# Taking 48 products of zeros out from in front of the attention scores of two groups

**Profile.** One profiled execution on the slowest core, in us unless ns is written; L12 is line 12 of the kernel. 1 busy time (PEld: TensorE's weight loads), 2 busy tenths in 40 slices (PEclk: granted clock), 3 DMA queues, 4 the chain that ended last, 5 costly groups with the idle time before them and its releaser, 6 DMA issues.

```text
span 714.8 us, 13027 instructions
## 1 busy us (share of the span) xinstructions
PE 559.8 (78%) x4219; PEld 410.8 (57%) x4232; DVE 468.6 (66%) x1267; ACT 388.4 (54%) x1405; POOL 248.5 (35%) x225
## 2 busy tenths in 40 slices
PE   3067655689984779987887389998887689997887
PEld 2024333356763456755765256776666568887676
DVE  5558998565668877876446779676664674444544
ACT  2156643499972356665656156763777456563221
POOL 0033321244441245642322036552222134553064
PEclk9688966799997899999989679999999899999799
DMA  9774369310037424214360023232111033232262
GB/s 281 174 249 158 101 189 247 95 31 17 3 104 172 98 82 136 76 60 142 110 118 16 1 75 104 76 105 59 32 31 30 0 95 117 79 112 62 61 193 55
DMA packets 67954, 70.48 MB, mean 99 GB/s; under 512 B 3632, under 2 KB 50992, under 8 KB 67888
## 3 DMA queue, kind: packets, MB, share of 16 engines
q1 hardware_dynamic: 67600, 68.86, 34.4%
q10 hardware_dynamic: 288, 0.79, 0.4%
HBM read 53.84 MB, written 15.79 MB: 97 GB/s over the span
## 4 chain that ended last, share of the span: by engine, by line
PE 43%; DVE 25%; ACT 10%; issue 7%; POOL 6%; DMA 6%; DVEq 1%; SPq 1%; another core or an unknown queue 0%; POOLq 0%; ACTq 0%
PE bank L892 7%; PE bank L677 6%; PE bank L668 5%; PE bank L670 4%; PE bank L669 4%; ACT b_p L923 4%; PE bank L765 4%; ACT a_p L923 3%; POOL b_p L1059 3%; PE bank L784 3%; PE bank L794 2%; DMA w_slot<-chunks_in_parts 2%; PE bank L714 2%; DVE a_nm L1240 2%; PE bank L733 2%
## 5 line engine op out<-in xcount | busy, mean ns | idle before, releaser
L923 ACT ACTIVATE a_p<-bank,a_nm 128x128 f32<-128x128 f32 x256 | 91.0, 375 | 65.8 <-DVE a_nm L1240 65.3
L1059 POOL TENSOR_TENSOR b_p<-b_p,b_sum 128x512 f32<-128x512 f32 x64 | 66.3, 1042 | 161.9 <-DVE b_sum L1218 161.8
L1080 POOL TENSOR_TENSOR work<-work 128x512 f32<-128x512 f32 x64 | 82.3, 1293 | 98.4 <-DMA work<-combine_rows 50.5
L923 ACT ACTIVATE b_p<-bank,b_nm 128x128 f32<-128x128 f32 x256 | 90.6, 388 | 30.7 <-DVE b_nm L1244 30.6
L668 PE MATMUL bank<-b_t_hi,w_slot 128*128 128x512 f32 x160 | 75.8, 473 | 7.5 <-ACT b_p L923 4.1
L892 PE MATMUL bank<-downs,work 128*128 128x128 f32 x512 | 69.9, 280 | 3.1 <-POOL work L1080 3.1
L892 PEld LDWEIGHTS bank<-downs,work 128*128 128x128 f32 x512 | 63.6, 191 | 10.8 <-POOL work L1080 4.8
L1244 DVE TENSOR_REDUCE b_nm<-bank 128x4 f32<-128x512 f32 x64 | 42.0, 687 | 42.3 <-PE bank L765 41.7
L1240 DVE TENSOR_REDUCE a_nm<-bank 128x4 f32<-128x512 f32 x64 | 43.6, 681 | 35.5 <-PE bank L714 35.4
L1065 POOL TENSOR_TENSOR a_p<-a_p,a_sum 128x512 f32<-128x512 f32 x32 | 33.3, 1040 | 96.2 <-DVE a_sum L1218 87.8
L670 PE MATMUL bank<-b_t_hi,w_slot 128*128 128x512 f32 x160 | 65.5, 409 | 0.0
(11 more groups left out here) (193 smaller groups left out, 1227.8 us busy)
## 6 DMA issues: line engine op xcount, KB each, us to landing
w_slot<-chunks_in_parts SPq DMA_DIRECT2D x96, 256.0 KB, 4.8
work<-combine_rows SPq DMA_DIRECT2D x32, 256.0 KB, 5.4
chunks_in_parts<-w_slot SPq DMA_DIRECT2D x8, 768.0 KB, 4.4
k_st<-k_stacked SPq DMA_DIRECT2D x8, 512.0 KB, 6.9
q_st<-q_stacked SPq DMA_DIRECT2D x8, 512.0 KB, 7.1
qk<-chunks_dram SPq DMA_DIRECT2D x8, 384.0 KB, 6.7
k_stacked<-k SPq DMA_DIRECT2D x8, 384.0 KB, 3.3
q_stacked<-q SPq DMA_DIRECT2D x8, 384.0 KB, 4.5
```

The source lines that it names most:

```text
L923: last = nc.scalar.activation(p[:, n, :], src[:, of(n)], ACT.Exp, bias=nm[:, n:n + 1], accum_out=total[:, n:n + 1])
L1059: b_shared.on(nc.gpsimd.tensor_tensor(p[:, :, :], p[:, :, :], spread(b_sum[:, h % 4, :], P), ALU.mult))
L1080: b_mixed.on(nc.gpsimd.tensor_tensor(hf[n % 4], hf[n % 4], c_b[e % 2], ALU.mult))
```

**Timings so far.**

| | before |
|---|---|
| median of 3 runs | 718.98 us (718.15 to 720.59) |
| the profiled execution's own time | 716.73 us |
| span of the profiled execution | 714.8 us |
| TensorE matmul busy | 559.8 us (78%) |
| VectorE busy | 468.6 us (66%) |
| ScalarE busy | 388.4 us (54%) |
| GpSimd busy | 248.5 us (35%) |
| mean granted TensorE clock | 0.909 |
| chain that ended last | PE 43%, DVE 25%, ACT 10%, issue 7%, POOL 6%, DMA 6% |

**Task.**

```python
q = split_heads(layernorm(x) @ wq + bq)          # 16 heads of 8
k = split_heads(ctx @ wk + bk); v = split_heads(ctx @ wv + bv)
logits = einsum('bhqd,bhkd->bhqk', q, k) / sqrt(8)
logits += (1.0 - mask) * -1e9
attn = softmax(logits) * group_prob
out = einsum('bhqk,bhkd->bhqd', attn, v)
x = x + out @ wo + bo
...   # quantised FFN, second attention, mixture of experts
```

**Patch.** No products of zeros ahead of the scores.

The first group had two products of zeros in each of its 16 units, the second group one, the other two groups none. Each multiplies a 128x128 tile of zeros in bf16 with 512 columns of zeros. After the change no group has any; the order of all other instructions stays.

```diff
 CPR = 3
 ROUNDS = (C1 + NCH) // CPR
-IDLE_PRODUCTS = (2, 1, 0, 0)
+IDLE_PRODUCTS = (0, 0, 0, 0)
```

**Outcome.** New time over old: 0.9959, so close to no change.

| | before | after |
|---|---|---|
| median of 18 runs | 720.57 us (717.71 to 722.21) | 717.62 us (714.90 to 719.66) |
| ratio | | 0.9959, 95% interval 0.9945 to 0.9972 |
| profiled execution, span | 714.8 us | 712.8 us |
| TensorE matmul busy | 559.8 us | 555.4 us |

The kernel is faster by 0.41%, about 3.0 us (2.0 to 4.0 us by the interval). Taken out were 48 products; TensorE's busy time over the span fell by 4.4 us.

A forecast was written before the change was run, and what follows sets the result against it. VectorE was taken to bound the first group's attention, TensorE the second's. Some 4.5 us off the path less 3 us for the lower clock left about 1.5 us: 718.98 - 1.5, about 717.5 us, range 711 to 725 us.

The forecast's parts named there:

- 4.5 us that come off the path: Both groups: removed products on the path, 3.1 us in the second group, about 0.8 and perhaps 0.6 us in the first.
- in the second group's scores TensorE sets the pace: Second group's attention, about 136 to 200 us: TensorE, busy 19.94 of 20 us at full clock, sets the pace.
- 4.9% of 64 us, 3.1 us: Second group's chain: its 16 products hold this share, about 0.21 us each where TensorE is dense, and should come off.
- The start of the first group: Before the first scores: two products take 1.01 us; removal gives about 0.8 us, since nothing else can run there.
- scattered pieces: First group, beyond its start: removing the products gives perhaps 0.6 us more on the path.
- The price of the clock: First group: more time at half clock without zeros; much hides behind VectorE, but an estimated 3 us reach the path.
- The fall itself: First group: TensorE has about a third less to do without zeros, so more of the group runs at half clock.
- 3 us for a unit's scores, transposes and weighted sums at half the clock: First group, per unit: some 1.5 us of work at full clock would take 3 us, against 1.9 us with zeros.
- the second group did not start later: Strongest opposing case: half clock through the first group, second group gets its clock later, 724 us; slower by over 0.3%: 0.33.

**Why the prediction was right, and which of its terms were not.**

The forecast was 717.5 us, a small gain of 1.5 us left over from 4.5 us that come off the path and 3 us that a lower clock costs. The kernel took 717.62 us against 720.57 us before. The direction was right. That the time was met to 0.1 us is luck: the forecast started from 718.98 us, the median of three runs, where 18 runs gave 720.57 us, and the gain was 3.0 us (2.0 to 4.0 us) and not 1.5 us. The two errors cancelled, and inside the sum two terms were too large in opposite directions.

**The main cause: in the second group's scores TensorE sets the pace, and the products of zeros stood in its way.** That step was right. With only these 16 products taken out the kernel was 0.40% faster (0.19 to 0.61%), as much as with all 48 out (0.41%). With 16 more put in it was 0.59% slower (0.37 to 0.81%). The stretch from 128 to 200 us, which holds 14 of the 16, took 71.39 us before, 69.35 us after, 69.56 us with only the second group's products out, 73.98 us with them doubled, and 71.36 to 71.46 us in the three runs that left the second group alone.

**Its size was too large in that stretch.** The chain of waits before put 4.9% of 64 us, 3.1 us, on these products, and the prediction took that whole sum off the path. Measured were 2.04 us in the stretch from 128 to 200 us, 0.15 us for each of its 14 products; doubling them cost 2.59 us there, 0.18 us each. (The time of the whole kernel, 2.9 us faster with an interval of 1.4 to 4.4 us, is too coarse to tell 2 from 3.1 us.) A chain shows who was last, not how close the next one was. Here the next one was ScalarE: its exponentials of the second layer went from 8.8% to 26.2% of that stretch's chain, and to 25.2% with only the second group's products out, and ScalarE is now busy for 19.68 of 20 us from 180 to 200 us. That ScalarE is what kept the gain down is read from these chains; no run made ScalarE faster to show it.

**The start of the first group was right.** Two products ahead of the very first scores were priced at 0.8 us. The first maximum after the scores' start comes 0.85 us sooner in each of the three runs without these two. Before, where TensorE starts at 37.59 us, and after, where it starts with the mask:

```profile
39.68 0.69 DVE L1240 TENSOR_REDUCE a_nm<-bank 128x4 f32<-128x512 f32 x1 [9.91 <-PE bank L714]
```

```profile
37.66 0.59 PE L709 MATMUL bank<-neg,ident_b 128*128 128x512 bf16 x1 [12.63 <-DMA q_st<-q_stacked]
...
38.90 0.69 DVE L1240 TENSOR_REDUCE a_nm<-bank 128x4 f32<-128x512 f32 x1 [8.80 <-PE bank L714]
```

A further 0.6 us of scattered pieces that the prediction added does not appear: from the first score instruction to the maximum that stands at 128 us before, it took 90.89 us before, 90.69 us with all 32 products of the first group out, and 90.56 us with only the first eight out.

**The price of the clock was the term that failed most.** The fall itself came as foreseen: with the first group's zeros out the granted clock from 40 to 100 us went from 0.87 to 0.67, and scores that took 0.39 us took 0.60 us where the clock was at half. But the 3 us that this was to cost on the path were not there. Its size was off at the unit: the prediction had 3 us for a unit's scores, transposes and weighted sums at half the clock, against 1.9 us with the zeros before. One such unit, its mask included, took 2.67 us (46.62 to 49.29 us in that run), against 2.00 us with its zeros at full clock before: 0.7 us more and not 1.1 us. And the path was off, since TensorE's time was not on it. By the prediction's sum, 1.4 us gained and 3 us lost, the first group alone was to make the kernel 1.6 us slower; with its products alone taken out it was 1.7 us faster (0.1 to 3.3 us). In the trace of that run the lead of 0.85 us from the start still stood at 0.76 us at the group's last maximum, at 91 us. It shrank to 0.20 us by 128 us, after the last of the first group's scores; the run with only the second group's products out, which kept the first group's, lost as much there against before (0.53 us). So no price of the clock can be told from the scatter, and the second group did not start later: its first maximum stood at 128.38 us, and at 128.48 us before. VectorE, not TensorE, is the busiest engine there, as the window from 80 to 100 us before shows:

```profile
80.00:100.00 20.00, 12.22 (x107) 6.95 (x106) 18.70 (x65) 12.16 (x45) 7.72 (x9) 0.85 0.57 149
```

The chain of before from 40 to 100 us says the same; its first lines are ScalarE and VectorE, and the products of zeros (L707) are not among those shown:

```profile
by line: ACT a_p L923 17.0%; DVE a_g L1234 13.0%; DVE a_nm L1240 10.0%; issue 9.2%; DVE w_slot L1181 6.6%; DVE a_sum L1218 2.8%; DVE hid L1329 2.5%; DVE qx L1212 2.3%; DVE mh L1334 2.3%; DVE hid L1325 2.2%; DVE a_n L1202 1.8%; DVEq L1191 1.
```

TensorE's slower products fit in its own idle time, and full clock on an engine that does not set the pace brought nothing that these runs can measure. The Trainium skill, "TensorE: Matmul & The Clock Gate", section "What's actually happening", says that activity releases the throttle. The trace agrees (0.87 with the zeros, 0.67 without).

**What stays open** is the first group's share. Its zeros out alone gave 0.24% (0.02 to 0.46%), the first eight out alone 0.22% (-0.04 to 0.49%), the second group's alone 0.40%; the sum is above the 0.41% of the whole change, though within the intervals. Three profiled executions with the same first group took 90.89, 91.35 and 93.31 us from the first score instruction to the same maximum, so single traces cannot settle it. Timed directly the share is 0.1 to 3.3 us, and doubling the first group's products cost 0.07% (-0.26 to 0.40%).

**What to carry to other kernels.**

Filler work that keeps an engine's clock up costs time where that engine sets the pace (here 0.15 to 0.18 us a product), and bought nothing measurable where another engine did; look at the busy share of the stretch, and not of the whole span, before putting it in or taking it out. When a piece is taken off the chain of waits, look who stands next: the gain can end where the next engine, here by the chain ScalarE at 19.11 of 20 us, takes over. Where a clock rises and falls at other moments in each execution, one trace against one trace can mislead by nearly as much as such a change is worth: 2.4 us between two executions of the same first group, against a gain of 3.0 us.

**What was not expected of the hardware.**

The same part of the program met the clock's rise and fall at different moments in different executions, and took up to 1.8 us longer. With only the first group's zeros out, VectorE stood at 199.84 us where it stood at 199.87 us before, on the same code from there on. The windows from 236 us on, of before:

```profile
236.00:240.00 4.00, 2.87 (x16) 1.62 (x16) 2.88 (x10) 1.63 (x3) 0.00 (x0) 0.82 0.20 44
240.00:244.00 4.00, 2.69 (x15) 1.47 (x14) 3.88 (x7) 1.36 (x3) 1.55 (x2) 1.00 0.31 89
```

and with the first group's zeros out:

```profile
236.00:240.00 4.00, 2.87 (x10) 1.51 (x8) 2.71 (x9) 1.07 (x2) 0.00 (x0) 0.50 0.18 47
240.00:244.00 4.00, 4.00 (x20) 2.82 (x20) 2.23 (x4) 1.76 (x3) 1.28 (x1) 0.69 0.30 90
```

The clock came back later in the second one, and the maximum that stood at 246.72 us before came at 248.51 us. The changed kernel lost 1.84 us at the same place, from a lead of 2.13 us to one of 0.29 us. From the statistics at 200 us to that maximum all seven kernels have the same code, and it took 46.85 us before, 46.88 us with only the first eight products out, and 47.99 to 48.69 us in the other five, the one with the second group's products doubled among them (48.27 us). So the 1.84 us are not shown to be a cost of the change; before's own trace was one of the two short ones.

The Trainium skill, "TensorE: Matmul & The Clock Gate", section "What's actually happening", says that the number of slow products varies from run to run of one kernel. The traces agree: with the same first group, the products of zeros took 0.59 us a pair at 45 us in one execution and 1.06 us in another.

The granted clock that the profile after gives is 1.00 from 36 to 52 us, while its score products took 0.60 and 0.61 us up to 49 us, as they do at half clock before. So the durations decide there. In the two traces that the fall from 0.87 to 0.67 is read from, clock and durations agree in these microseconds.
